# A cross-attention and ternary-weight feed-forward block on one core: the one-time part ahead of its row loop is put in another order, with three weight loads issued from ScalarE's queue

## The chip, the cores and the metric

The kernel runs on one core of a Trainium2 chip. The metric is the time of one execution on the device, in microseconds (us), as the median over several executions. Everything happens in one launch. The engines are TensorE (PE), VectorE (DVE), ScalarE (ACT) and GpSimd (POOL); SyncE (SP) issues DMAs.

## The reference

Eight rows (batch entries) of 512 tokens by 512 features pass through a gated cross-attention and a gated feed-forward. What matters of it:

```python
q = layernorm(x) @ Wq.T + bq          # 16 heads of 32
k = ctx @ Wk.T + bk                   # ctx: 64 tokens for each row
v = ctx @ Wv.T + bv
p = softmax(clip(masked(q k / sqrt(32)), -50, 50))
delta = layernorm(rs * ((p v) @ Wo.T + bo)) * gamma + beta
x1 = x + tanh(g_xattn) * delta
# bit_linear: activations rounded to 8 bits by their row maximum,
# weights rounded to -1, 0, 1 times their mean magnitude
gate = silu(bit_linear(layernorm(x1), gate_w, gate_b))      # 512 -> 2048
val = bit_linear(layernorm(x1), val_w, val_b)
out = x1 + tanh(g_ffn) * bit_linear(gate * val, out_w, out_b)   # 2048 -> 512
```

## The kernel before

The program is written engine by engine; every engine runs its list in order and waits on semaphores. A function `body(b, ...)` holds one row's stage: the feed-forward of row b, the attention of row a = b + 1 and the first layer norm of row c = b + 2, in four steps t of 128 tokens, each with four slots n. `rows` calls it for b = -1 (named FIRST), 0, a loop over 1 to 5, 6 and 7. Ahead of `rows` every engine has a one-time part. The one-time part and `body(-1)` together, the prologue, do this:

- **One-time part.** PE transposes Wk, Wv, the cleaned context, Wq and Wo (`transposes`), and makes keys and values of all rows in fp32 (`projected`, four products for keys, four for values). Wq and Wo are split into a high and a low f16 part (`highs` on ACT, `lows` on DVE) after scaling by a power that comes from their largest magnitude. That maximum is found by `largest` (over the free axis) and then `largest_of_all` (`partition_all_reduce` on POOL, line 696), five times: Wq, Wo, the query bias, the keys, the values. `scale_up` on DVE turns it into a factor. DVE adds the biases to keys and values and replaces non-finite numbers (`clean`, lines 1343 to 1347); ACT makes the high part of the keys, DVE the low (line 1453); both go to a scratch tensor in DRAM, from where `load_keys` fetches a row's keys.
- **The first row's normed input** is transposed on PE (`first_h_transpose`). For all later rows, ACT and POOL make a high and a low half (`h_high`, `h_low`) in one buffer, `both16[0]`, and a DMA transposes them (`h_T`). The attention's output does the same by `c_high`, `c_low`, `c_T` with two buffers, in every row, the first one too.
- **Ternary weights.** `gate_w`, `val_w` and `out_w` (n = 0, 1, 2), in four chunks each of 1 MB (`load_w`), get their sum of magnitudes on ACT (`sum_abs`, line 744), a total on PE (`weight_total`), a scale on DVE (`weight_scale`), rounding (`round_w` on ACT, line 750, or `weight_round` on DVE), clipping on DVE (`weight_clip`), transposes on PE (`weight_transpose`, eight groups through four PSUM banks) and a copy out of PSUM (`weight_copy`, on ACT or DVE).
- **`body(-1)`** has the queries of row 0 (`query`, ACT reads them out in three operations, DVE makes the low halves in `q_low`) at t = 0, the scores and exponentials (`scores`, `exps`, `bound`) at t = 1, weighted values (`weighted`, `attention_out`) at t = 2, and at t = 3 the output product (`project`), the new x and its rounding (`statistics`, `new_x`, `x1_stats`, `input_scale`, `round_input`). The first product of `gate_val` in `body(0)` (line 1542) is the first work of the regular feed-forward.

The order on SyncE is by hand, too. In the stage of row -1:

```python
if b is FIRST and t == 2:
    sp.wait_ge(s_wtr, W_GROUPS)
    for i in range(W_CHUNKS - 1):
        load_w(2, i)
```

## Time and profile before

| what | value |
|---|---|
| median of three executions | 789.41 us (789.35 to 790.25) |
| the profiled execution | 790.48 us |
| its span, first to last instruction | 788.6 us |
| mean granted TensorE clock | 0.965 |
| busy: PE, DVE, ACT, POOL | 706.3, 627.2, 531.9, 315.9 us |
| first feed-forward product starts at | 148.12 us |

The profile gives for each instruction its start and its length. A releaser is what ended the idle time ahead of an instruction. PEclk is the granted clock of TensorE as a share of 2.4 GHz, so 0.50 is 1.2 GHz. Start times below are from the span's start.

### The profile page before, as it was taken

To read this page: it belongs to the slowest core of one execution; us is meant where nothing else is said; L and a number is where in the kernel's file an instruction comes from. 1 tells how busy PE (TensorE), PEld (TensorE's weight loads), DVE (VectorE), ACT (ScalarE), POOL (GpSimd) and SP (SyncE) were. 2 spreads that over 40 slices of the span, in tenths; PEclk is the share of its full clock that TensorE was granted. 3 is DMA by queue.
4 is the path that set the end of the run, shared out by engine and by line. 5 is a ranking of instruction groups with operands and counts; after the bars stand their busy time and mean duration, and the time that the engine had idled before them with its cause. 6 is when DMAs were issued, how large, how long until landed. Compare 5 with 4: busy or idle time off the path is not lost.

```text
span 788.6 us, 13489 instructions
## 1 busy us (share of the span) xinstructions
PE 706.3 (90%) x4214; PEld 337.3 (43%) x4214; DVE 627.2 (80%) x1297; ACT 531.9 (67%) x691; POOL 315.9 (40%) x485
## 2 busy tenths in 40 slices
PE   4586755778999999999999999999999999999997
PEld 4342332333444444444444444444444544454443
DVE  6787959389777987798779877987788787778885
ACT  3356866676856885679567865796579657856554
POOL 5100133332455345444454445444634552354340
PEclk9798786799999999999999999999999999999999
DMA  8482276511354426432643354335433543243412
GB/s 293 136 319 84 87 225 138 138 29 41 82 118 96 100 57 133 96 81 69 126 103 80 83 119 105 76 80 120 112 73 80 112 103 67 55 81 81 95 41 67
DMA packets 181182, 82.36 MB, mean 104 GB/s; under 512 B 160262, under 2 KB 160518, under 8 KB 180507
## 3 DMA queue, kind: packets, MB, share of 16 engines
q1 hardware_dynamic: 181146, 81.93, 42.5%
q8 instruction: 18, 0.29, 0.2%
q14 instruction: 18, 0.14, 0.1%
HBM read 39.41 MB, written 10.51 MB: 63 GB/s over the span
## 4 chain that ended last, share of the span: by engine, by line
PE 44%; DVE 29%; issue 10%; ACT 7%; DMA 6%; POOL 3%; SPq 0%; DVEq 0%; POOLq 0%; ACTq 0%
PE psum L1576 17%; PE psum L1542 12%; PE psum L1567 7%; DMA arena<-arena 4%; DVE psum L1106 2%; PE psum L1546 2%; ACT arena L853 2%; DVE delta L1164 1%; DVE stats L1145 1%; DVE arena L1111 1%; DVE stats L1061 1%; DVE xmax L1191 1%; DVE delta L1173 1%; DVE stats L1179 1%; PE psum L1603 1%
## 5 line engine op out<-in xcount | busy, mean ns | idle before, releaser
L1542 PE MATMUL psum<-ternary,xqT 128*128 128x512 f16 x1024 | 260.3, 381 | 3.6 <-DVE xqT L1136 2.5
L1542 PEld LDWEIGHTS psum<-ternary,xqT 128*128 128x128 f16 x1024 | 98.0, 98 | 122.9 <-issue 5.7
L1567 PE MATMUL psum<-ternary,arena 128*128 128x512 f16 x496 | 121.6, 379 | 1.7 <-DMA arena<-arena 1.7
L612 POOL TENSOR_TENSOR rstd<-var_e,minus_half 128x1 f32<-128x1 f32 x64 | 39.8, 623 | 200.3 <-DVE var_e L1157 109.9
L790 ACT ACTIVATE arena<-psum,dequant 128x512 f32<-128x512 f32 x128 | 86.5, 680 | 47.2 <-PE psum L1546 47.1
L1576 PE MATMUL psum<-wo_hi,arena 128*128 128x512 f16 x256 | 84.8, 394 | 9.2 <-DMA arena<-arena 8.2
L1576 PE MATMUL psum<-arena,wq_hi 128*128 128x512 f16 x256 | 77.9, 386 | 7.7 <-ACT arena L844 6.8
L1119 DVE TENSOR_REDUCE hmax<-arena 128x1 f32<-128x1024 f32 x64 | 77.6, 1213 | 0.8
L798 ACT ACTIVATE arena<-arena,round_c,hscale 128x1024 f32<-128x1024 f32 x62 | 73.6, 1237 | 2.1 <-DVE hscale L1131 2.0
L1546 PE MATMUL psum<-bias_parts,inv_rows 128*128 128x512 bf16 x192 | 73.0, 380 | 0.0
L830 ACT ACTIVATE arena<-arena,round_c 128x1024 f16<-128x1024 f32 x62 | 70.9, 1144 | 0.3
L651 POOL TENSOR_TENSOR arena<-arena 128x512 f16<-128x512 f32 x28 | 39.1, 1398 | 76.7 <-ACT arena L780 70.0
L1567 PEld LDWEIGHTS psum<-ternary,arena 128*128 128x128 f16 x496 | 46.5, 98 | 54.5 <-issue 3.8
L1106 DVE SCALAR_TENSOR_TENSOR psum<-psum,dequant,valb_b 128x512 f32<-128x512 f32 x64 | 48.2, 753 | 18.8 <-PE psum L1542 18.8
L1111 DVE TENSOR_TENSOR arena<-psum,arena 128x512 f32<-128x512 f32 x64 | 44.3, 692 | 13.3 <-ACT arena L790 11.7
L1114 DVE SCALAR_TENSOR_TENSOR arena<-psum,dequant,arena 128x512 f32<-128x512 f32 x64 | 46.3, 745 | 9.5 <-ACT arena L790 9.0
L1576 PE MATMUL psum<-wo_lo,arena 128*128 128x512 f16 x128 | 50.4, 393 | 0.0
L1576 PE MATMUL psum<-arena,wq_lo 128*128 128x512 f16 x128 | 49.3, 385 | 0.0
L1623 PE MATMUL psum<-vcur,arena 128*64 128x66 f32 x1024 | 39.5, 235 | 10.1 <-DVE arena L1219 4.1
L1145 DVE BATCH_NORM_STATS2 stats<-psum 128x6 f32<-128x512 f32 x32 | 22.3, 696 | 31.6 <-PE psum L1576 31.6
L853 ACT ACTIVATE arena<-psum,scur 128x512 f32<-128x512 f32 x64 | 46.5, 774 | 1.3 <-PE psum L1604 0.8
L806 ACT ACTIVATE arena<-x_both,round_c,xscale 128x512 f32<-128x512 f32 x32 | 26.1, 815 | 29.4 <-DVE xscale L1201 29.2
(192 smaller groups left out, 1286.1 us busy)
## 6 DMA issues: line engine op xcount, KB each, us to landing
arena<-in_x SPq DMA_DIRECT2D x64, 256.0 KB, 2.8
out<-arena SPq DMA_DIRECT2D x31, 256.0 KB, 2.3
arena<-in_L_ffn_gate_w SPq DMA_DIRECT2D x4, 1024.0 KB, 10.3
arena<-in_L_ffn_out_w SPq DMA_DIRECT2D x3, 1024.0 KB, 7.9
ternary<-in_L_ffn_val_w SPq DMA_DIRECT2D x2, 1024.0 KB, 10.7
kcur<-k_scratch SPq DMA_DIRECT2D x64, 32.0 KB, 2.2
arena<-arena SPq DMA_TRANSPOSE x106, 3.0
ternary<-in_ctx SPq DMA_DIRECT2D x1, 1024.0 KB, 5.5
```

The costliest lines, as they stand in the source:

```text
L790: A.activation(gs[:, t % 2, n * CW:(n + 1) * CW], psG[n % 2], ACT.Silu, scale=dequant[:, t, 0:1]).then_inc(silu_done.sem, 1)
L798: A.activation(gs[:, t % 2, cols], gs[:, t % 2, cols], ACT.Identity, scale=hscale[:, t:t + 1], bias=round_c[:, 0:1]).then_inc(hq_ready.sem, 1)
L830: A.activation(hid16[:, cols], gs[:, t % 2, cols], ACT.Identity, bias=round_c[:, 2:3]).then_inc(h16_ready.sem, 1)
L853: A.activation(probs[:, j, :], psA[(j + 1) % 2][:], ACT.Exp, scale=scur[:, 0:1], bias=scur[:, 1:2]).then_inc(p_ready.sem, 1)
L1106: V.scalar_tensor_tensor(out=psV[n % 2], in0=psV[n % 2], scalar=dequant[:, t, 1:2], in1=valb_b[:, n * CW:(n + 1) * CW], op0=ALU.mult, op1= ...
L1111: V.tensor_tensor(part, psV[n % 2], part, ALU.mult).then_inc(hid_ready.sem, 1)
L1114: V.scalar_tensor_tensor(out=part, in0=psV[n % 2], scalar=dequant[:, t, 1:2], in1=part, op0=ALU.mult, op1=ALU.mult).then_inc(hid_ready.sem, 1)
L1119: V.tensor_reduce(hmax[:, t, h:h + 1], gs[:, t % 2, h * F // 2:(h + 1) * F // 2], AX, ALU.max, apply_absolute_value=True).then_inc(hm_read ...
L1542: ins = M.matmul(ps[:], xqT[:, t % 2, k, :], w[:, k, cols], start=(k == 0), stop=(k == KC - 1 and not biased))
L1546: ins = M.matmul(ps[:], inv_rows[:, t % 2, :], bias_parts[:, at:at + CW], start=False, stop=True)
L1567: ins = M.matmul(psO[:], hidT[t % 2][:, k, :], wo2[:, k, :], start=(k == 0), stop=(k == FC - 1))
L1576: ins = M.matmul(ps[:], lhsT, rhs, start=(n == 0), stop=(n == len(pairs) - 1))
```

## The change

It touches the prologue, and in every row the buffers ahead of the DMA transposes. In parts:

1. The five maxima over partitions are found by a PE transpose of the column, a DVE maximum of the row and a PE product with ones. POOL's `partition_all_reduce` is gone.
2. All four tiles of row 0 have places of their own (`x0`) and are loaded early.
3. ACT, not DVE, adds the key bias. ACT sums all magnitudes of `gate_w` and `val_w` in the one-time part; the gate chunks are rounded in `body(-1)` at t = 0, transposed after the scores at t = 1.
4. Row 0's keys and values are fetched from SBUF, not from the scratch in DRAM.
5. Row 0's attention output is transposed on PE (`first_c_transpose`), and split by ACT and DVE.
6. The projection scales, and rounding and clipping of `val_w`, stand on DVE at the end of t = 1, ahead of half of the gate copies.
7. In all rows the normed input uses both buffers `both16[t % 2]`, with a semaphore each.
8. Three of the four `out_w` loads are issued by ACT after the gate copy, not by SP.

The core of the diff. The list of SP (and the place of `x0`):

```diff
+        x0 = [xa[:, 0, :], xa[:, 1, :], room(4)[:, 0:D], room(4)[:, D:2 * D]]
...
-                sp.dma_start_transpose(hT_both[:, :, t * P:(t + 1) * P], both16[0]).then_inc(hT_loaded.sem, 16)
+                sp.dma_start_transpose(hT_both[:, :, t * P:(t + 1) * P], both16[t % 2]).then_inc(hT_loaded[t % 2].sem, 16)
...
-                    if b is FIRST and t == 2:
-                        sp.wait_ge(s_wtr, W_GROUPS)
-                        for i in range(W_CHUNKS - 1):
-                            load_w(2, i)
+                    if b is FIRST and t == 1:
+                        normed_x(c, 2)
...
             load_w(1, 0)
+            load_w(1, 1)
             sp.wait_ge(s_pe, N_ACT)
-            load_w(1, 1)
             load_w(1, 2)
```

POOL, and in ACT the buffers of the loop, then `c_high`, then what ACT does at t = 0, at t = 1 behind the exponentials, and in the one-time part:

```diff
-            def largest_of_all(n):
-                pool.wait_ge(s_amax1, n + 1)
-                G.partition_all_reduce(amax[:, n:n + 1], amax1[:, n:n + 1], P,
-                                       bass.bass_isa.ReduceOp.max).then_inc(s_amax, 1)
...
             def h_high(row, t):
-                if t == 2:
-                    wait(act, cT_loaded[0], row - 1, 16 * (NT // 2))
-                else:
-                    last, u = ahead(row, t, -1)
-                    wait(act, hT_loaded, last, 16 * (u + 1))
                 if row is FIRST + 2 and t == 0:
                     act.wait_ge(s_vmax, KC // 2)
+                elif row is FIRST + 2 and t >= 2:
+                    wait(act, hT_loaded[t % 2], row, 16)
+                elif t >= 2:
+                    wait(act, cT_loaded[t % 2], row - 1, 16 * (NT // 2))
+                else:
+                    wait(act, hT_loaded[t % 2], row - 1, 16 * (NT // 2))
...
+                    if b is FIRST:
+                        act.wait_ge(s_c0_tr, t + 1)
+                        A.copy(cT_hi[:, :, t * P:(t + 1) * P],
+                               first_c_bank(t).rearrange("p (k n) -> p k n", k=KC)).then_inc(s_c0_hi, 1)
+                        return
...
+                        if b is FIRST and t == 0:
+                            round_w(0, n)
...
+                        if b is FIRST:
+                            for i in range(W_CHUNKS // 2):
+                                round_w(1, i)
+                            for g in range(W_GROUPS // 2):
+                                weight_copy(0, g)
+                            act.wait_ge(s_wtr, W_GROUPS)
+                            for i in range(W_CHUNKS - 1):
+                                A.dma_start(raw_w[2][i], out_w[i * P:(i + 1) * P, :]).then_inc(s_wt[2][i], 16)
...
+            for m in range(KC):
+                i = N_ACT + N_QO + m
+                act.wait_ge(s_pe, i + 1)
+                A.activation(kv_raw[:, (m // 2 + 1) % 2, m % 2 * D:(m % 2 + 1) * D], bank[i % SETUP_BANKS],
+                             ACT.Identity, bias=bk_c[:, m:m + 1]).then_inc(s_kraw, 1)
+                if m % 2:
+                    first_h_high(2 + m // 2)
+            for c in range(W_CHUNKS):
+                sum_abs(0, c)
+            for c in range(W_CHUNKS - 1):
+                sum_abs(1, c)
             act.wait_ge(s_up, 4)
             A.activation(k_cut[:, 0, :], kT_all, ACT.Identity, scale=up[:, 3:4]).then_inc(s_khi, 1)
+            sum_abs(1, W_CHUNKS - 1)
```

DVE: the low half of the first attention output, the end of t = 1, the end of t = 0, the maxima, and the end of the one-time part:

```diff
+                def first_c_low(t):
+                    dve.wait_ge(s_c0_hi, t + 1)
+                    cols = slice(t * P, (t + 1) * P)
+                    V.tensor_tensor(cT_lo[:, :, cols], first_c_bank(t).rearrange("p (k n) -> p k n", k=KC),
+                                    cT_hi[:, :, cols], ALU.subtract).then_inc(s_c0_lo, 1)
...
                     if b is FIRST and t == 1:
-                        for i in range(NPAIR // 2):
+                        for i in range(NPAIR // 4):
                             bound(i)
+                        projection_scales()
+                        for i in range(NPAIR // 4, NPAIR // 2):
+                            bound(i)
+                        for i in range(W_CHUNKS // 2, W_CHUNKS):
+                            weight_round(1, i)
+                        for i in range(W_CHUNKS // 2):
+                            weight_clip(1, i)
...
                     if b is FIRST and t == 0:
                         values_up()
+                        for i in range(W_CHUNKS):
+                            weight_clip(0, i)
+                        weight_scale(1)
+                    if b is FIRST and t == 1:
                         dve.wait_ge(s_wcopy, W_GROUPS // 2)
...
+            def row_max(n):
+                dve.wait_ge(s_amaxT, n + 1)
+                V.tensor_reduce(row_max_at[:, n:n + 1], row_bank, AX, ALU.max).then_inc(s_rmax, 1)
...
+                if i == KC:
+                    row_max(3)
+                if i == KC + 2:
+                    weight_scale(0)
                     scale_up(3)
...
+            x_stats(1, 0)
+            row_max(4)
+            q_low(0, 0)
+            q_low(0, 1)
+            x_shift(1, 0)
+            weight_sum(1)
             rows(dve, body)
```

PE: the maxima; the start of t = 3; t = 2 behind `weighted(i)`; t = 0 behind `query(1)`; the end of t = 1; the one-time part:

```diff
+            def largest_in_a_row(n):
+                if n:
+                    pe.wait_ge(s_up, n)
+                pe.wait_ge(s_amax1, n + 1)
+                M.transpose(row_bank, amax1[:, n:n + 1], eye[:]).then_inc(s_amaxT, 1)
+            def largest_to_all(n):
+                pe.wait_ge(s_rmax, n + 1)
+                M.matmul(all_max[:, n:n + 1], ones[0:1, :], row_max_at[:, n:n + 1], start=True,
+                         stop=True).then_inc(s_amax, 1)
...
+                        if b is FIRST and t == 3:
+                            pe.wait_ge(s_c0_lo, NT)
+                            for g in range(SETUP_BANKS):
+                                weight_transpose(1, g)
                         if not (t == 2 and att):
                             project(*nxt)
...
+                            if b is FIRST and i:
+                                first_c_transpose(i - 1)
...
+                        if b is FIRST and (t, i) == (0, 1):
+                            largest_in_a_row(4)
+                            largest_to_all(4)
+                            weight_total(1)
...
+                    if b is FIRST and t == 1:
+                        pe.wait_ge(s_free_dve, N_QO + N_KV - KC)
+                        for g in range(W_GROUPS):
+                            weight_transpose(0, g)
...
             for r in range(KC):
                 product(projected(lambda k: ctxT_all[:, k, r * P:(r + 1) * P], lambda k: wvT[:, k, :]))
-                if r == 0:
-                    weight_total(0)
+            largest_in_a_row(3)
+            largest_to_all(3)
+            weight_total(0)
             rows(pe, body)
```

## Rows read from the trace of the kernel before

**Rows 1.** Busy time in stretches: length, PE, PEld, DVE, ACT, POOL; PEclk, DMA share, GB/s

```profile
0.00:148.10 148.10, 91.38 (x515) 52.06 (x516) 107.99 (x189) 88.42 (x107) 36.62 (x58) 0.83 0.57 179
207.00:287.70 80.70, 78.85 (x480) 36.67 (x481) 66.86 (x145) 58.38 (x79) 38.55 (x58) 1.00 0.44 99
```

**Rows 2.** Who waited for whom, 210 to 700 us: total, times, longest

```profile
DVE stats L1061 <- DMA arena<-in_x: 14.3, 5, 3.0
```

**Rows 3.** Timeline of PE in the prologue: start, length, instruction, idle before it and releaser

```profile
33.38 0.77 PE L1520 MATMUL psum<-eye,arena 128*128 128x128 f32 x4
33.99 7.03 PE L1727 MATMUL psum<-ternary 128*128 128x512 f32 x16
...
65.01 0.59 PE L1576 MATMUL psum<-arena,wq_hi 128*128 128x512 f16 x2
...
77.14 1.03 PE L1576 MATMUL psum<-arena,wq_hi 128*128 128x512 f16 x2 [6.79 <-ACT arena L844]
...
92.35 2.04 PE L1512 MATMUL psum<-eye,arena 128*128 128x128 f16 x16 [2.47 <-ACT ternary L756]
...
112.67 3.46 PE L1623 MATMUL psum<-vcur,arena 128*64 128x66 f32 x64 [1.63 <-DVE arena L1219]
124.32 0.59 PE L1576 MATMUL psum<-wo_hi,arena 128*128 128x512 f16 x1 [8.19 <-DMA arena<-arena]
...
148.12 1.02 PE L1542 MATMUL psum<-ternary,xqT 128*128 128x512 f16 x4 [1.03 <-issue]
```

**Rows 4.** Timeline of DVE in the prologue

```profile
67.44 0.15 DVE L1356 TENSOR_SCALAR amax<-amax 128x1 f32<-128x1 f32 x1 [5.31 <-POOL amax L696]
...
68.08 0.69 DVE L1343 TENSOR_SCALAR ternary<-arena 128x1024 f32<-128x1024 f32 x1
...
72.73 2.35 DVE L1453 SCALAR_TENSOR_TENSOR ternary<-ternary,up 128x2048 f16<-128x2048 f32 x1
...
76.13 1.28 DVE L1416 TENSOR_TENSOR arena<-psum,delta 128x512 f32<-128x512 f32 x2
...
78.43 4.62 DVE L1044 TENSOR_SCALAR arena<-arena 128x2048 f32<-128x2048 f32 x4
...
83.21 0.69 DVE L1086 TENSOR_TENSOR arena<-arena 64x512 f16<-64x512 f32 x1
...
96.56 2.48 DVE L1056 TENSOR_SCALAR ternary<-psum 128x1024 f16<-128x1024 f16 x4
...
123.19 0.15 DVE L1325 TENSOR_TENSOR rs_down<-amax 128x1 f32<-128x1 f32 x1
...
125.21 1.53 DVE L1339 TENSOR_TENSOR arena<-arena,bo_parts 128x512 f32<-128x512 f32 x1
...
129.25 2.18 DVE L1044 TENSOR_SCALAR arena<-arena 128x2048 f32<-128x2048 f32 x1
131.35 0.69 DVE L1145 BATCH_NORM_STATS2 stats<-psum 128x6 f32<-128x512 f32 x1
...
151.37 0.69 DVE L1061 BATCH_NORM_STATS2 stats<-arena 128x6 f32<-128x512 f32 x1 [3.54 <-DMA arena<-in_x]
```

**Rows 5.** Timeline of ACT in the prologue

```profile
69.73 6.05 ACT L750 ACTIVATE arena<-arena,round_c,wrec 128x2048 f32<-128x2048 f32 x3
76.30 0.78 ACT L844 ACTIVATE arena<-psum,bq_c,down_q 128x512 f32<-128x512 f32 x1 [0.52 <-DVE vmax L1457]
...
78.39 0.78 ACT L844 ACTIVATE arena<-psum,bq_c,down_q 128x512 f32<-128x512 f32 x1
```

**Rows 6.** Timeline of POOL at the projection scales and at the prologue's end

```profile
124.91 1.29 POOL L656 TENSOR_TENSOR arena<-arena 128x512 f16<-128x512 f32 x1 [8.24 <-ACT arena L863]
...
140.37 1.27 POOL L643 TENSOR_TENSOR arena<-delta,outb_b 128x512 f32<-128x512 f32 x1
145.93 1.16 POOL L651 TENSOR_TENSOR arena<-arena 128x512 f16<-128x512 f32 x1 [4.30 <-ACT arena L780]
```

**Rows 7.** Timeline of SP: start and length of a DMA's issue, what it moves

```profile
110.19 1.37 SPq L419 DMA_DIRECT2D arena<-in_L_ffn_out_w  x3
```

More of the change, by code:

```diff
@@ L428, in load_keys @@
             def load_keys(row):
-                wait_alone(sp, s_met_sp, sc_done, row - 1, NPAIR)
+                if row is not FIRST + 1:
+                    wait_alone(sp, s_met_sp, sc_done, row - 1, NPAIR)
+                keys = k_cut.rearrange("p two (m b t) -> p (two m) b t", m=KC, b=B) if row is FIRST + 1 else k_dram
                 for i in range(HPC):
@@ L673, in body @@
                         result(*ahead(b, t, -2))
-                    attend = att and t == 2
+                    attend = att and t == 2 and b is not FIRST
                     if attend:
@@ L761, in norm @@
                 wait(act, sh1, row, t + 1)
-                A.activation(xa[:, t % 2, :], xa[:, t % 2, :], ACT.Identity, scale=rstd[:, 0, t:t + 1],
+                tile = x0[t] if row is FIRST + 1 else xa[:, t % 2, :]
+                A.activation(tile, tile, ACT.Identity, scale=rstd[:, 0, t:t + 1],
                              bias=shift1[:, t:t + 1]).then_inc(h_ready.sem, 1)
@@ L856, in c_high @@
                 def c_high(t):
-                    last, u = ahead(a, t, -2)
-                    wait(act, cT_loaded[t % 2], last, 16 * (u // 2 + 1))
-                    if t == 0 and pre:
-                        wait(act, hT_loaded, c, 16 * 2)
+                    if b is FIRST:
[3 more added lines that the diff above has]
+                        return
+                    if t >= 2:
+                        wait(act, cT_loaded[t % 2], a, 16)
+                    elif pre:
+                        wait(act, hT_loaded[t % 2], c, 16)
+                    else:
+                        wait(act, hT_loaded[t % 2], a, 16 * (NT // 2))
                     wait(act, c_ready, a, t + 1)
@@ L966, in _ @@
             first_h_high(0)
+            for t in range(2, NT):
+                norm(0, t)
             highs(1, wo_hi)
@@ L1216, in attention_out @@
                     last, u = ahead(a, t, -2)
-                    wait(dve, cl_ready, last, u + 1)
+                    if b is FIRST and t >= 2:
+                        dve.wait_ge(s_c0_tr, t - 1)
+                    elif b is FIRST + 1 and t < 2:
+                        dve.wait_ge(s_c0_tr, t + 3)
+                    else:
+                        wait(dve, cl_ready, last, u + 1)
                     wait(dve, den_ready, a, t + 1)
@@ L1582, in query @@
                     elif m == 0:
-                        wait(pe, hT_loaded, a, 16 * NT)
+                        for i in range(2):
+                            wait(pe, hT_loaded[i], a, 16 * NT // 2)
                     if m == 1:
@@ L1626, in weighted, with first_c_transpose @@
                     ins.then_inc(pv_done.sem, 1)
+                def first_c_transpose(t):
+                    wait(pe, c_ready, 0, t + 1)
+                    if t >= 2:
+                        pe.wait_ge(s_c0_lo, t - 1)
+                    for k in range(KC):
+                        ins = M.transpose(first_c_bank(t)[:, k * P:(k + 1) * P], c_tok[:, t % 2, k * P:(k + 1) * P],
+                                          eye[:])
+                    ins.then_inc(s_c0_tr, 1)
                 def project(row, t):
-                    wait(pe, cT_loaded[t % 2], row, 16 * (t // 2 + 1))
+                    if row is FIRST + 1:
+                        pe.wait_ge(s_c0_lo, t + 1)
+                    else:
+                        wait(pe, cT_loaded[t % 2], row, 16 * (t // 2 + 1))
                     rows_t = slice(t * P, (t + 1) * P)
```

219 lines of the change are left out of this document (94 added, 125 removed).

## The prediction

> **What bounds the kernel now.** I read the stretches of busy time first, then the timeline of each engine over the prologue, then the chain of waits. In the loop TensorE is the bound: a row takes 80.70 us, and PE is busy for 78.85 of them at PEclk 1.00 [rows 1]. Ahead of the first feed-forward product at 148.12 it is not: PE is busy for 91.38 us of 148.10, DVE for 107.99, and PEclk averages 0.83. So the change must earn its time before 148 us, or in the 1.85 us of PE idle time that each row of the loop has.
>
> In the prologue the chain goes from engine to engine. DVE waits 5.31 us for POOL's maximum over the keys [rows 4]. PE waits 6.79 us ahead of the third query product, and 8.19 us for a DMA transpose ahead of the output product [rows 3]. DVE waits 3.54 us for a tile of x, whose load was held on SP behind the last transposes of the normed input [rows 4]. The change attacks each of these. What it puts in their place is the question, so I followed each engine's new list in order. All start times below are on the old trace's scale.
>
> **Up to the values.** The first two maxima leave POOL and cost PE and DVE a few operations of 0.1 to 0.2 us, so the factor for Wq is ready near 24.5 instead of 28. But ACT now does `norm` of tiles 2 and 3, which needs DVE to have finished the low half of Wq, ahead of `highs` of Wo. I place the last high part near 34.7 and the first key product at 33.9, which is where it already stands: 33.99 [rows 3]. Nothing is won. Sixteen fp32 passes take 7.03 us and make two products, so the eight products take 28.1 us, with 1.3 us of transposes between: end at 63.3. PE is idle for some 2.3 us just before. An idle time of 2.47 us is followed in the trace by 16 transposes in 2.04 us, those at 83 us having taken half of that, so after it the engine ran at 1.2 GHz [rows 3]. With the first 4 us at half rate the end is 65.3. Both ends stay open; I take 65.3, the nearer row. The old end is 65.01, where the first query product starts.
>
> **To the end of the one-time part.** `row_max(3)` on DVE waits for a transpose that PE issues only behind all value products, so DVE starts cleaning values at 65.8 (before: 68.08 [rows 4], behind 5.31 us of waiting). From there DVE works without a gap. From 68.08 to 76.13 it cleaned, cut the keys (2.35) and took a maximum, so cleaning a half and its maximum is 5.7 us. The list: 5.7 for the first half, 1.3 for the bias of two value products (1.28 by its row), 1.5 for three scales and a sum of 0.15 to 0.6 us each, 5.7 for the second half, 2.5 for the keys' low part and a maximum, 1.4 for x statistics, 2.8 for two `q_low` of two operations of 0.69 each, 0.3 for a shift and `weight_sum(1)` [rows 4]. That is 21.2 us: 87.0. Low parts of keys come later than before by 7 us, which the shorter fetch from SBUF covers: they are needed by the scores, near 100.
>
> **The new wait.** PE's list has `weight_total(1)` between the second and the third query, and it waits for `weight_sum(1)`, the last item of DVE's one-time part. So the third query cannot start before 87.3; it started at 77.14 [rows 3]. Queued behind it are query 3, the scores and all weight transposes. PE has been idle for some 7 us, as before at 77.14, so the product is slow: 12 matmuls at 1.2 GHz, 4.9 us, end 92.2. ACT then takes 2.1 us for a query (78.39 less 76.30), rounds a gate chunk in 2.0 (a third of 6.05), and takes 2.1 for the last query [rows 5]: 98.5. DVE: 1.4 for `q_low`, 1.6 for the values' scale: 101.5. Before, DVE had done this by 96.56 [rows 4]. Behind it stand four gate clips, which the old order had done in DVE's time at 78.43: 4.6 us [rows 4], then a scale, statistics, POOL's root and the shift, 2.7: 108.8.
>
> **The end of t = 1 on DVE.** Four `bound`, 2.5 us by the row of the same shape at 68.08 (0.69, 0.62 from start to start); projection scales; rounding two chunks of `val_w`, two operations each of the clip's shape, 4.8; two clips, 2.3; four copies, 2.5. The projection scales took 6.06 us from 123.19 to 129.25. In them a subtraction of 128x512 took 1.53 us, beside a POOL operation that runs from 124.91 to 126.20, against 0.69 of the same kind elsewhere [rows 4, 6]. In the new list POOL has nothing to do then, so I take 4.3 and keep 6.06 for the range. The Trainium skill, SBUF — State Buffer, section "SBUF: two separate sides", says that an operation of the vector engine with two inputs in SBUF and one of GpSimd that reads there lock each other out for a whole instruction. By that rule the 4.3 holds, by the row as it stands the sum would be 1.7 us longer; the trace agrees with the rule, in that 1.53 us. Sum: 108.8 + 2.5 + 4.3 + 4.8 + 2.3 + 2.5 = 125.2.
>
> `weighted(1)` waits for those copies, since it writes banks 0 and 1, so 125.2 is where the attention output starts to flow. ACT is not later: exponentials, two chunks (2.0 each) and four copies end near 119.
>
> **Row 0's output.** First statistics and tile 0, 2.1 us. Then PE alternates: a transpose (four in 0.77), a `weighted` (half of 3.46, 1.7), twice, a second transpose between [rows 3]; then DVE's 0.9, the last transpose 0.8, ACT's 0.6, DVE's 0.7. At 1.2 GHz that ends at 135.0, at full rate at 133.5; I take 134.5. What is removed here is real: the 8.19 us of waiting and four DMA transposes. But PE waits for all four low halves, then does four groups of `val_w` transposes (8 in 0.5 at full rate, half of what 16 took at 92.35 over two: 2.1) before `project`. That has 13 matmuls; four take 1.02, at 0.22 each [rows 3]: 2.8. DVE's statistics start at 139.6. Before: 131.35 [rows 4]. That is 8.3 later.
>
> **What is given back.** From 131.35 to the arrival of x at 151.37 the old kernel took 20.0 us, of which POOL was idle for 4.30 on an ACT copy that waited for a transpose: one buffer for all tiles [rows 4, 6]. With two buffers this wait is gone. POOL ends the residual at 141.64, 10.3 us behind the statistics; add the low half, 1.16; the transpose's issue and the load end 4.3 us behind it (151.37 less 147.09). Sum 15.7. ACT's list (three sums, six copies, a norm) releases `round_input` only 0.7 later, inside this. So x arrives at 139.6 + 15.7 = 155.3, 3.9 later than before. PE's first feed-forward product is later by about 4, too, and DVE sets the pace until 200. From there on nothing is shorter or longer.
>
> **The title's edit.** SP issued the three loads in 1.37 us [rows 7]. On ACT the same stands near 119, and ACT next has to act at 128. It is covered by 9 us; without that cover it costs 1.4. The 3 MB are wanted by `sum_abs(2)` near 134. I price it at 0. Double buffers in the loop: 0, by the first rival's argument below.
>
> The span is then 788.6 + 3.9 = 792.5, the profiled execution 790.48 + 3.9 = 794.4. That execution lies 1.1 above the median shown, so the median goes to 793.3.
>
> **Rivals.**
> - *The loop pays.* DVE waited five times, 14.3 us in all, for x at a row's start, a wait of the same kind as the 3.54 above [rows 2]. The second buffer lets that load go 3 us earlier in each of six rows. It is a gain only as far as PE's 1.85 us per row shrink. If half returns, 5.5 us: 787.8. It decides the sign from 0.65 us a row on, and makes the kernel measurably faster from 0.95. Against it: PE runs without a gap through that place, and its gaps stand elsewhere. Chance 0.2 for faster, with an earlier start of t = 1 than I found counted in.
> - *No difference.* PE stays at full rate for the first key product (2.0 us) and for the third query (2.3): 789 to 791. Chance 0.19.
> - *Much slower.* PE falls to 1.2 GHz in the pause before 134.5. Weight transposes and `project` take 4.9 us more: 798.2. The old output product also started behind an idle time. Chance 0.09.
> - *The forecast*, 791.0 to 797.5: chance 0.52.
> - That the change doesn't do what it says I see no place for: every removed wait is removed.
>
> **How the numbers follow.** A measurement of this kernel can tell about 0.2%, 1.6 us, from no change. The forecast's case is slower almost throughout (its lowest end is at the bound), the much slower one wholly: slower 0.60, same 0.20, faster 0.20. The range leaves out half of the faster case and the worst of the slow one: 787.5 to 797.5; the forecast's own is 791.0 to 797.5.
>
> **What the new profile would show.** No POOL all-reduce; key products from about 34, in the first of which PEclk is 0.5; DVE's cleaning of values at about 66; a PE idle time of some 7 to 9 us that ends at 87 with a releaser on DVE (`weight_sum`); DVE idle from 87 to 94; gate copies on DVE at 123; the first statistics of a product at 140, the first feed-forward product at about 152; rows of 80.7 us. Wrong I would be if that PE wait ended near 80, or if the row got shorter by half a microsecond; and if `project` started before 132.

## The result and the profile after

| what | before | after |
|---|---|---|
| median, us | 789.83 (789.35 to 790.62, 4 runs) | 795.57 (794.53 to 796.80, 4 runs) |
| ratio of after to before | | 1.0072, 95% interval 1.0054 to 1.0090 |
| the profiled execution, its span | 790.48, 788.6 | 796.80, 794.9 |
| mean granted clock | 0.965 | 0.961 |
| first product of `project` read by DVE | 131.35 | 140.95 |
| the tile of x that DVE waits for arrives | 151.37 | 157.10 |
| first feed-forward product | 148.12 | 155.62 |

The changed kernel is slower by 5.7 us. The forecast was slower by 3.9 us (793.3), with 787.5 to 797.5 as the range.

The stretches of busy time of the changed kernel, once for the part ahead of the feed-forward and once for a row of the loop (columns as in [rows 1]):

```profile
0.00:156.00 156.00, 100.11 (x548) 56.82 (x549) 105.21 (x194) 92.08 (x111) 27.16 (x49) 0.81 0.51 165
213.00:293.70 80.70, 78.92 (x482) 36.68 (x480) 66.76 (x145) 58.00 (x79) 38.60 (x59) 1.00 0.43 97
```

In a stretch as long as the one in [rows 1], 80.70 us, PE is idle for 1.78 us, as before 1.85. The row of the loop has its old length: from the store of a tile to that of the same tile of the next row SP takes 80.8 us in both kernels (376.02 to 456.85 before, 382.32 to 463.16 after). The loss is all in the first line. POOL works there 27.2 us and not 36.6, DVE 105.2 and not 108.0: the change does take work away. It takes longer all the same, since the engines wait for each other more. Who waited for whom in the loop (216 to 706 us) has not changed either, next to [rows 2]:

```profile
DVE stats L1072 <- DMA arena<-in_x: 14.5, 5, 3.0
```

PE's timeline over the prologue (lines of the changed kernel: L1798 keys and values, L1622 queries and `project`, L1523 `weight_total`, L1558 `weight_transpose`, L1670 `weighted`), next to [rows 3]:

```profile
32.89 8.69 PE L1798 MATMUL psum<-ternary 128*128 128x512 f32 x16 [2.28 <-DVE wo_lo L1400]
...
82.03 0.58 PE L1535 MATMUL psum<-row_max,ones 1*128 1x1 f32 x2 [3.20 <-DVE row_max L1383]
85.19 0.59 PE L1523 MATMUL psum<-wsum,ones 128*128 128x1 f32 x2 [2.57 <-DVE wsum L1027]
85.64 1.01 PE L1622 MATMUL psum<-arena,wq_hi 128*128 128x512 f16 x2
...
115.40 4.05 PE L1558 MATMUL psum<-eye,arena 128*128 128x128 f16 x32 [7.77 <-ACT ternary L750]
...
124.63 1.89 PE L1670 MATMUL psum<-vcur,arena 128*64 128x66 f32 x32 [3.23 <-DVE ternary L1063]
...
134.52 0.38 PE L1558 MATMUL psum<-eye,extra 128*128 128x128 f16 x4 [1.45 <-issue]
...
136.56 1.06 PE L1558 MATMUL psum<-eye,ternary 128*128 128x128 f16 x8
```

The third query starts at 85.64 where it started at 77.14 [rows 3]. It stands behind the broadcast of the fifth maximum (82.03) and `weight_total(1)` (85.19), and both wait for DVE, with POOL nowhere in it. The 8.19 us of waiting for a DMA transpose ahead of `project` are gone, as the change meant.

DVE's timeline, next to [rows 4]:

```profile
63.81 0.28 DVE L1383 TENSOR_REDUCE row_max<-psum 1x1 f32<-1x128 f32 x1 [5.46 <-PE psum L1530]
...
93.00 0.69 DVE L1097 TENSOR_TENSOR arena<-arena 64x512 f16<-64x512 f32 x1 [7.87 <-ACT arena L846]
...
97.07 0.69 DVE L1097 TENSOR_TENSOR arena<-arena 64x512 f16<-64x512 f32 x1 [2.68 <-ACT arena L846]
...
99.96 5.58 DVE L1051 TENSOR_SCALAR arena<-arena 128x2048 f32<-128x2048 f32 x4
...
122.10 2.48 DVE L1063 TENSOR_SCALAR ternary<-psum 128x1024 f16<-128x1024 f16 x4
...
133.72 0.69 DVE L1243 TENSOR_TENSOR arena<-psum,arena 128x512 f16<-128x512 f32 x1 [0.77 <-ACT arena L858]
...
140.95 0.70 DVE L1156 BATCH_NORM_STATS2 stats<-psum 128x6 f32<-128x512 f32 x1 [6.54 <-PE psum L1622]
...
157.10 0.69 DVE L1072 BATCH_NORM_STATS2 stats<-arena 128x6 f32<-128x512 f32 x1 [0.58 <-DMA arena<-in_x]
```

Three waits carry the loss: 7.87 us at 93 for the late third query, 2.68 us for the fourth, and 6.54 us ahead of 140.95 for PE's transposes and product. POOL and ACT at the places that matter, next to [rows 6] and [rows 7]:

```profile
99.74 1.31 POOL L665 TENSOR_TENSOR arena<-arena 128x512 f16<-128x512 f32 x1 [16.87 <-ACT arena L776]
...
151.17 1.15 POOL L665 TENSOR_TENSOR x_both<-arena,x_both 128x512 f16<-128x512 f32 x1
```

```profile
119.48 1.35 ACTq L923 DMA_DIRECT2D arena<-in_L_ffn_out_w  x3
120.88 0.62 ACT L776 CAST x_both<-arena 128x512 f16<-128x512 f32 x1 [2.52 <-issue]
127.80 0.59 ACT L858 CAST arena<-psum 128x512 f16<-128x512 f32 x1 [6.30 <-PE psum L1681]
```

The three loads cost ACT 1.35 us of issuing, and it is idle for 6.30 us soon after.

### The profile page after: what moved, and what is told of

It is laid out like the page before. It is cut to its first block, busy times and chain, and to the rows that moved or that the text cites. A ratio compares the mean times of both kernels' runs of the same rounds, so it can differ in the third digit from the quotient of the medians.

```text
span 794.9 us, 13515 instructions
## 1 busy us (share of the span) xinstructions
PE 713.9 (90%) x4245; PEld 342.2 (43%) x4245; DVE 625.0 (79%) x1302; ACT 533.1 (67%) x695; POOL 306.1 (39%) x476
## 4 chain that ended last, share of the span: by engine, by line
PE 49%; DVE 28%; issue 9%; ACT 6%; DMA 4%; POOL 3%; DVEq 0%; POOLq 0%; ACTq 0%; SPq 0%
PE psum L1622 18%; PE psum L1588 12%; PE psum L1613 7%; PE psum L1798 4%; DMA arena<-x_both 2%; PE psum L1592 2%; DVE psum L1117 2%; ACT arena L851 2%; DVE stats L1156 2%; DVE delta L1175 1%; DVE xmax L1202 1%; DVE stats L1190 1%; DVE stats L1072 1%; DVE delta L1184 1%; PE psum L1650 1%
## 5 line engine op out<-in xcount | busy, mean ns | idle before, releaser
L626 POOL TENSOR_TENSOR rstd<-var_e,minus_half 128x1 f32<-128x1 f32 x64 | 40.0, 625 | 208.9 <-DVE var_e L1168 116.6
L1622 PE MATMUL psum<-wo_hi,arena 128*128 128x512 f16 x256 | 83.7, 389 | 1.0 <-issue 1.0
L1622 PE MATMUL psum<-arena,wq_hi 128*128 128x512 f16 x256 | 79.2, 392 | 1.6 <-DMA arena<-x_both 1.4
L620 POOL TENSOR_TENSOR rstd<-var_e,minus_half 128x1 f32<-128x1 f32 x32 | 18.1, 566 | 88.8 <-DVE var_e L1080 88.8
L1622 PE MATMUL psum<-arena,wq_lo 128*128 128x512 f16 x128 | 50.0, 390 | 0.0
L1622 PE MATMUL psum<-wo_lo,arena 128*128 128x512 f16 x128 | 49.8, 389 | 0.0
L842 ACT ACTIVATE arena<-psum,bq_c,down_q 128x512 f32<-128x512 f32 x32 | 24.8, 775 | 33.9 <-PE psum L1622 25.9
L1670 PE MATMUL psum<-vcur,arena 128*64 128x66 f32 x1024 | 38.9, 231 | 7.1 <-DVE ternary L1063 3.2
```

Source lines behind the costliest of these rows:

```text
L1622: ins = M.matmul(ps[:], lhsT, rhs, start=(n == 0), stop=(n == len(pairs) - 1))
```

## The experiments

Edits are against the changed kernel, and ratios against the kernel before, each with its 95% interval. The changed kernel's own is 1.0072. The kernel before was measured again with each group of runs and had medians of 788.1 to 789.8 us, so small differences between runs are to be read from the ratios, 0.001 being 0.8 us. Key products take one of two times in different executions of one and the same list, as the experiment with work ahead of the keys shows; so starts are compared with the fourth `row_max` on DVE as zero where two profiles differ there (63.8 or 62.2 us).

**The wait named in the prediction.** PE's total of val_w's sums, and the broadcast of the fifth maximum that stands in front of it, go behind the last query.

```diff
 if b is FIRST and (t, i) == (0, 1):
     largest_in_a_row(4)
+if b is FIRST and (t, i) == (0, 3):
     largest_to_all(4)
     weight_total(1)
```

> PE's broadcast of the fifth maximum and its total of the val weights are moved behind the fourth query product; all else as in the changed kernel. My account (the third query product is held by the total, and with it the query copies, scores and gate clips): the third query starts near 79 instead of 85.6, ACT reads it out from about 86 instead of 90.9 (its norm of the next row's first tile, which waits for DVE until 85, is then the limit), and everything up to the first feed-forward product moves 5 us earlier: ratio to before about 1.001 (790.6 us). Rival, that DVE's and ACT's lists bind here anyway: at most 1.5 us is won, ratio above 1.005. If the ratio is above 1.0035 my account of the place is wrong by more than half.

Measured: 788.90 us, ratio 0.9987 (0.9973 to 1.0000). DVE:

```profile
86.30 0.69 DVE L1097 TENSOR_TENSOR arena<-arena 64x512 f16<-64x512 f32 x1 [2.76 <-ACT arena L846]
...
133.99 0.70 DVE L1156 BATCH_NORM_STATS2 stats<-psum 128x6 f32<-128x512 f32 x1 [6.53 <-PE psum L1622]
...
150.20 0.69 DVE L1072 BATCH_NORM_STATS2 stats<-arena 128x6 f32<-128x512 f32 x1 [0.78 <-DMA arena<-in_x]
```

The 7.87 us in front of the low halves are 2.76. Seen from the fourth `row_max` the statistics come at 71.8 and not 77.1, x at 88.0 and not 93.3: 5.3 us, and the median falls by 6.7. The third query starts at 77.08 there and runs at full rate, and what ends DVE's 2.76 us is ACT's list. This one place in PE's list accounts for the loss of the whole change, and the rest of the change is then worth about 1 us, by the interval 0 to 2. The run moves two operations and doesn't part them: by the rows of the changed kernel the broadcast alone would have let the third query go no earlier than 82.4, the total made it 85.64.

**The order behind the attention output.** `project` of tile 0 goes ahead of all transposes of val_w. In the changed kernel four of their eight groups stand in front of it (a group is eight transposes).

```diff
 if b is FIRST and t == 3:
-    pe.wait_ge(s_c0_lo, NT)
-    for g in range(SETUP_BANKS):
-        weight_transpose(1, g)
 project(*nxt)
 if b is FIRST and t == 3:
-    for g in range(SETUP_BANKS, W_GROUPS):
+    pe.wait_ge(s_c0_lo, NT)
+    for g in range(W_GROUPS):
         weight_transpose(1, g)
```

> PE does row 0's first output product ahead of all val weight transposes instead of behind four of them. The product's statistics then start on DVE 2.5 us or more earlier (138.5 or less instead of 140.95). My account: ACT's list of sums, copies and the rounding of the input, which ended at 148.3 together with DVE's scale, becomes the limit, so only about 1.5 us of it shows at the load of the next x and at the end: ratio about 1.0055. Rival, the statistics are the limit to the end: 2.5 to 4 us, ratio 1.002 to 1.004. Rival, nothing there binds: ratio 1.0072.

Measured: 792.25 us, ratio 1.0037 (1.0021 to 1.0053). DVE:

```profile
134.16 0.70 DVE L1156 BATCH_NORM_STATS2 stats<-psum 128x6 f32<-128x512 f32 x1 [1.50 <-PE psum L1622]
...
152.97 0.69 DVE L1072 BATCH_NORM_STATS2 stats<-arena 128x6 f32<-128x512 f32 x1 [1.26 <-DMA arena<-in_x]
```

The wait of 6.54 us is 1.50, so the statistics come 5.2 us earlier by the zero above, but x only 2.6. The 5.2 us hold the clock as well as the order: the product follows PE's last transpose of the attention output at once and runs at full rate (131.15, 0.38 us for a matmul, where the changed kernel has 0.63 at 137.41). The rest is lost behind ACT's list, which still has three sums and six copies ahead of `round_input`: ACT works without a pause from 131.35 and rounds at 145.13. The ratio is the one that was set down for the rival, 1.002 to 1.004; it came so since both the gain in front (2.5 us expected) and what is left of it at x (1.5) had been put too low, and ACT's list does bind. PE's first feed-forward product (150.81) comes 3.2 us earlier by the zero above, and the median gains 3.3.

**The clock in that place.** PE does six products into a bank that `project` overwrites, in its idle time ahead of the transposes.

```diff
 if b is FIRST and t == 3:
+    for _ in range(6):
+        M.matmul(psA[0][:], wo_hi[:, 0, 0:P], wo_hi[:, 0, :], start=True, stop=True)
     pe.wait_ge(s_c0_lo, NT)
```

> Edit: between its last transpose of row 0's attention output and the first transposes of val_w, PE does six fp16 products of 128x512 (0.22 us each at full rate) on a bank that project overwrites; nothing else changes. In the changed kernel PE stands idle for 1.45 us there (and 1.06 just before), and then runs the transposes and half of project at 1.2 GHz: the first statistics on DVE come 6.5 us behind its last low half, not 4.9 as predicted. Theory (the idle stretches put the clock down): with work in that gap transposes and project run at full rate, the statistics wait becomes about 5 us, x arrives some 1.1 to 1.6 us earlier, ratio to before near 1.0055. Rival (these small transposes are slow for another reason, such as their weight loads): the wait stays at 6.5, ratio 1.0072.

Measured: 793.65 us, ratio 1.0063 (1.0045 to 1.0081). PE, PEclk and DVE:

```profile
131.32 1.46 PE L1711 MATMUL psum<-wo_hi 128*128 128x512 f16 x6
132.89 0.40 PE L1558 MATMUL psum<-eye,extra 128*128 128x128 f16 x4
...
134.24 0.61 PE L1558 MATMUL psum<-eye,ternary 128*128 128x128 f16 x8
```

PEclk, in stretches as in [rows 1] (PE alone), twice in the changed kernel and once here:

```profile
134.00:135.00 1.00, 0.48 (x9) 1.00 0.00 0
135.30:138.60 3.30, 3.30 (x26) 0.52 0.02 5
...
132.80:137.50 4.70, 4.55 (x44) 1.00 0.01 3
```

```profile
137.69 0.70 DVE L1156 BATCH_NORM_STATS2 stats<-psum 128x6 f32<-128x512 f32 x1 [4.86 <-remote]
...
153.76 0.69 DVE L1072 BATCH_NORM_STATS2 stats<-arena 128x6 f32<-128x512 f32 x1 [1.51 <-DMA arena<-in_x]
```

The fourth group of transposes takes 0.61 us where it took 1.06, and the wait is 4.86, the 4.9 of the prediction. (`remote` stands where the profile names no releasing instruction; in the other runs it is PE's product.) In the changed kernel the granted clock is still full when the transposes start at 134.52, and falls to 1.2 GHz from about 135 to 138.5, which takes in most of the transposes and the first part of the product. With work in the 1.45 us of idle time it doesn't fall: that gap cost 1.7 us. Seen from the fourth `row_max` x comes 1.7 us earlier, too (153.76 less 62.21). The ratio moves by 0.0009, inside both intervals; the profile shows the gain, the median alone would not.

**The edit of the title.** The loads go back to SyncE's queue.

```diff
-act.wait_ge(s_wtr, W_GROUPS)
-for i in range(W_CHUNKS - 1):
-    A.dma_start(raw_w[2][i], out_w[i * P:(i + 1) * P, :]).then_inc(s_wt[2][i], 16)
 ...
+if b is FIRST and t == 2:
+    sp.wait_ge(s_wtr, W_GROUPS)
+    for i in range(W_CHUNKS - 1):
+        load_w(2, i)
```

> The three output weight loads go back to SP's queue, at t = 2 of the first stage, as in the kernel before; the rest of the changed kernel stays. They are then issued behind SP's transpose of the next row's tile 1, near 125 instead of 119.5. My account: the sums of them begin on ACT at 133.6, so some 8 us are left for 3 MB and the end moves by less than 0.8 us either way: ratio 1.006 to 1.0085. Rival, the title's edit pays: the sums wait for the loads or the x loads queue behind them, 2 us or more slower, ratio above 1.0095.

Measured: 796.55 us, ratio 1.0078 (1.0056 to 1.0100). SP issues them between a load of x for the residual and the next tile:

```profile
121.35 1.37 SPq L430 DMA_DIRECT2D arena<-in_L_ffn_out_w  x3
```

The two ratios differ by 0.0006, far inside intervals of 0.002 each way: no difference is shown. The profile has a small one. Without the loads, ACT casts the next half of the normed input at 116.63 and not at 120.88, and POOL's `h_low` then falls on one of DVE's clips of val_w, POOL first:

```profile
117.33 1.99 POOL L669 TENSOR_TENSOR x_both<-arena,x_both 128x512 f16<-128x512 f32 x1 [10.99 <-ACT x_both L780]
```

```profile
118.22 2.18 DVE L1052 TENSOR_SCALAR extra<-extra 128x2048 f32<-128x2048 f32 x1
```

The same clip takes 1.22 us in the changed kernel (119.83). Seen from the fourth `row_max` (62.19) the statistics are 0.7 us later than in the changed kernel, x is 0.3 and the first feed-forward product (154.60) 0.6 later. So in the profiles the loads on ACT's queue keep two operations apart, by chance of the order, and that comes to 0.6 us at most.

**The second buffer.** The normed input goes through one buffer again, with the waits that go with it.

```diff
-sp.dma_start_transpose(hT_both[:, :, t * P:(t + 1) * P], both16[t % 2])...
+sp.dma_start_transpose(hT_both[:, :, t * P:(t + 1) * P], both16[0])...
 def h_high(row, t):
-    elif row is FIRST + 2 and t >= 2:
-        wait(act, hT_loaded[t % 2], row, 16)
+    elif t % 2:
+        wait(act, hT_loaded[0], row, 16 * (t // 2 + 1))
+    elif row is FIRST + 2:
+        wait(act, hT_loaded[1], row, 16)
...
```

`h_high` and `h_low` write `both16[0]` for every tile, and the waits of `c_high` are changed to match.

> Edit: the second buffer for the normed input is taken back (all four tiles of a row through one buffer, with the waits that go with it), the rest of the change stays. The prediction's term: the second buffer takes away 4.30 us of waiting before the second tile of x arrives, so one buffer would cost 4.3 us once: ratio near 1.0126. Theory after reading the changed kernel's trace: tile 2's transpose lands near 151.1 there and ACT wants the buffer at 149.07, so ACT is held 2.0 us, but POOL is busy until 151.2 anyway, so x comes only 0.5 us later: ratio 1.0078. Rival (the loop gains from the second buffer, hidden in the changed kernel by something else): rows of the loop become longer than 80.70 us, 1 us each would make the ratio 1.015.

Measured: 795.71 us, ratio 1.0081 (1.0064 to 1.0099). ACT at the second half of that stage, DVE at the arrival of x, a stretch of the loop, and DVE's wait in the loop:

```profile
153.12 0.62 ACT L778 CAST arena<-arena 128x512 f16<-128x512 f32 x1 [2.48 <-DMA arena<-arena]
```

```profile
159.78 0.69 DVE L1074 BATCH_NORM_STATS2 stats<-arena 128x6 f32<-128x512 f32 x1 [2.20 <-DMA arena<-in_x]
```

```profile
213.00:293.70 80.70, 78.60 (x476) 36.73 (x481) 66.70 (x144) 58.11 (x79) 38.60 (x59) 1.00 0.43 97
```

```profile
DVE stats L1074 <- DMA arena<-in_x: 14.4, 5, 3.0
```

ACT waits for a transpose again (2.48 us), and x comes 17.4 us behind the statistics (142.42) instead of 16.2: 1.2 us in this profile (of an execution 3.5 us above the median of its run), and 0.0009 in the ratio, 0.7 us, which is inside both intervals. The prediction had put 4.3 us on this buffer. In the loop nothing depends on it: a tile's stores stand 80.8 us apart here, too. It is where the clearest loss of the old list seemed to be [rows 6], and it is worth about 1 us in the new one, since POOL is busy with the residual until 151.2 anyway.

**Work ahead of the key products.** Ten fp32 passes, and in a later run four, on a bank that nobody reads, in PE's 2.28 us of idle time.

```diff
 pe.wait_ge(s_free_act, N_ACT)
+for _ in range(5):   # 2 in the later run
+    M.matmul(psO[:], wkT[:, 0, 0:P], ctxT_all[:, 0, :], start=True, stop=True)
 for m in range(KC):
```

> Five fp32 products of 512 columns whose result nobody reads are put on PE ahead of the first key product, into a free bank, to fill its idle time of 2.3 us there. In the changed kernel the first two key products take 8.7 us where a full clock gives 7.0. My account: PEclk is 1.0 for them, the value products end about 1.5 us earlier (62.1 instead of 63.5) and the whole chain behind moves by as much: ratio about 1.0055. Rival, the chain behind is set by DVE's cleaning or by ACT, not by the value products: ratio 1.0072.

> Edit: two fp32 products of 128x512 (four passes, near 0.45 us each) on PE ahead of the key products, on a bank nobody reads, in its idle time of 2.28 us there; ten passes in an earlier run ended 1.9 us too late. Theory (the pause decides the clock): four passes end near 32.3, the key products start at 32.9 as before and run at full rate in every execution, 7.1 us for the first 16 passes instead of 8.7; the fourth row_max comes at 62.2 and not 63.8. In some executions it was at 62.2 anyway, so the median gains 0.8 to 1.6 us against the changed kernel: ratio 1.0052 to 1.0062. Rival (a later product is at 1.2 GHz instead, or this work does not hold the clock): ratio 1.0072 or more and 63.8.

Measured: with ten passes 798.53 us, ratio 1.0102 (1.0076 to 1.0129); with four 793.97, ratio 1.0070 (1.0057 to 1.0083). PE with ten:

```profile
30.50 4.46 PE L1815 MATMUL psum<-ternary 128*128 128x512 f32 x10
34.80 7.03 PE L1798 MATMUL psum<-ternary 128*128 128x512 f32 x16
```

PE with four:

```profile
30.62 1.88 PE L1815 MATMUL psum<-ternary 128*128 128x512 f32 x4
32.80 7.13 PE L1798 MATMUL psum<-ternary 128*128 128x512 f32 x16 [0.30 <-DVE wo_lo L1400]
```

Both bring the key products to full rate, 7.0 to 7.1 us instead of 8.69. Ten passes overrun the gap by 1.9 us. That explains that nothing is won, but not that the median is 3 us above the changed kernel's (2.4 by the ratios, whose intervals overlap): its profile has the fourth `row_max` at 64.1, only 0.3 later. Four passes fit, the fourth `row_max` comes at 62.17 as expected, and still the ratio does not move measurably. One reason can be read in the run with both orders, whose list up to here is that of the changed kernel:

```profile
32.85 7.10 PE L1796 MATMUL psum<-ternary 128*128 128x512 f32 x16 [1.35 <-DVE wo_lo L1400]
```

There the idle time was 1.35 us, behind transposes that had run slower, and the key products ran at full rate by themselves. Of the eight profiles of lists that are the same up to here (the changed kernel's and those of seven edits further on), five have the first key products at about 7.1 us and three at 8.7 to 8.8, the changed kernel's among these. So the 1.6 us are there to win only in a part of the executions.

**Both orders together.**

> Both orders that won on their own: the total of val_w's sums behind the fourth query, and row 0's first output product ahead of the transposes of val_w. Alone they took 6.7 and 3.3 us off the changed kernel's median. If the two places lie one behind the other on the same path, they add: 795.6 - 6.7 - 3.3 = 785.6, ratio to before 0.995. If the first only moved the wait to where the second wins, the sum stays near 788.9, ratio 0.9987.

The two edits above, in one list. Measured: 788.73 us, ratio 0.9993 (0.9980 to 1.0007). They do not add. DVE:

```profile
129.97 0.70 DVE L1156 BATCH_NORM_STATS2 stats<-psum 128x6 f32<-128x512 f32 x1 [1.50 <-remote]
...
142.59 0.42 DVE L1147 TENSOR_SCALAR xqT<-psum 128x512 f16<-128x512 f16 x1 [5.24 <-PE psum L1603]
...
148.35 0.68 DVE L1072 BATCH_NORM_STATS2 stats<-arena 128x6 f32<-128x512 f32 x1
```

The statistics come 4.0 us earlier than with the first order alone (133.99), but the rounded input is late: DVE waits 5.24 us for its transpose, since ACT does its sums and copies from 127.65 to 140.95 without a pause before it rounds. PE's first feed-forward product starts at 147.53, 1.0 us earlier than with the first order alone (148.51). x is read at 148.35, 1.9 us earlier than there (150.20), but the last store of the profile only 1.0, as the first feed-forward product (see "The sum" below). The queue behind the new place is ACT's.

**The gate weight first.** Both orders, and on ACT and DVE the copies of the transposed gate weight ahead of the rounding and clipping of val_w; DVE's part of that goes between the attention outputs.

```diff
 # ACT, t == 1
+for g in range(W_GROUPS // 2):
+    weight_copy(0, g)
 for i in range(W_CHUNKS // 2):
     round_w(1, i)
-for g in range(W_GROUPS // 2):
-    weight_copy(0, g)
 # DVE, t == 1
-for i in range(W_CHUNKS // 2, W_CHUNKS):
-    weight_round(1, i)
-for i in range(W_CHUNKS // 2):
-    weight_clip(1, i)
 ...
 # DVE, t == 2, slot n
+if b is FIRST and t == 2 and n in (1, 2):
+    weight_round(1, n + 1)
+if b is FIRST and t == 2 and n == 3:
+    weight_clip(1, 0)
 # DVE, end of t == 2
+if b is FIRST and t == 2:
+    weight_clip(1, 1)
```

> As the run with both orders, and more: ACT copies the gate weight's transposed groups ahead of rounding val_w, DVE copies its four ahead of rounding and clipping two chunks of val_w (4.8 and 2.3 us), which go behind the attention outputs of row 0. If DVE's list in front of those copies is what row 0's attention output waits for, as the prediction says, it starts up to 7 us earlier; DVE then has to fit 7.1 us of val_w into the 10 us of t = 2, of which it is busy for 7, so I expect 3 to 4 us of it to stay: ratio 0.991. Rival (PE's scores, ACT or POOL set that time): no gain over the run with both orders.

Measured: 785.27 us, ratio 0.9951 (0.9935 to 0.9967). It beats both kernels, though by half of what was expected (0.991). DVE:

```profile
109.78 2.48 DVE L1063 TENSOR_SCALAR ternary<-psum 128x1024 f16<-128x1024 f16 x4
...
129.90 0.70 DVE L1156 BATCH_NORM_STATS2 stats<-psum 128x6 f32<-128x512 f32 x1 [1.32 <-remote]
...
147.05 0.69 DVE L1072 BATCH_NORM_STATS2 stats<-arena 128x6 f32<-128x512 f32 x1 [0.85 <-DMA arena<-in_x]
```

DVE's copies start 46.0 us behind the fourth `row_max` (63.79 here); with the first order alone it was 53.2 (115.39 less 62.21), in the changed kernel 58.3. So 7.2 us come from this edit, 5.1 from the first order. From the fourth `row_max` x comes at 83.3 us, in the changed kernel at 93.3: 10.0 us, the first feed-forward product (145.29) comes 10.3 us earlier, and the median falls by 10.3 (9.5 by the ratios). With the four passes ahead of the keys added:

> The fastest order so far (total behind the fourth query, output product ahead of val_w's transposes, gate weight's copies ahead of val_w's rounding; 785.3 us) and the two products ahead of the key products. If those take 0.8 to 1.6 us off the changed kernel, they take as much off here: ratio to before 0.993 to 0.994; if not, 0.995.

Measured: 785.58 us, ratio 0.9966 (0.9953 to 0.9978). No gain from them here either. In this profile they start at 31.40 and not at 30.62, end too late for the gap, and the fourth `row_max` stands at 62.39.

## Why the prediction was right, point by point

**The new wait.** Right in place, kind and size. The prediction had the third query at no earlier than 87.3 behind `weight_sum(1)`; it was 85.64, behind `wsum`, which that function makes. DVE's list of 21.2 us from the fourth `row_max` to that sum was 21.3 (63.81 to 85.14). The run that takes the total, with the broadcast in front of it, out of that place and changes nothing else gives back 6.7 us, so the cause is shown.

**Up to the values.** The key products start at 32.89 (33.9 predicted) and ran at 1.2 GHz for their first part, as assumed, but at a price of 1.66 us and not 2.0. With 0.6 us less between the products and behind them, the list was 2.0 us early at 63.81.

**What ate that lead.** At the last low half of the attention output, 134.4, the prediction's 134.5 holds, but by luck: the lead of 2.0 us is eaten by errors of the other sign. 0.3 us go at the third query's start, and 0.6 at the end, where the attention output took 9.9 us from DVE's last copy (124.49) and not 9.3. The largest is the third: the four gate clips took 5.58 us and not 4.6. They lie beside POOL's `h_low` at 99.74, which in the old order they did not. All clips on this tile in the changed kernel:

```profile
L1051 DVE TENSOR_SCALAR arena<-arena x8: 1214/1218/2176, 100.0 to 188.7; 128x2048 f32<-128x2048 f32 x8
```

One of them took 2.18 us, the median is 1.22: the difference is the 0.96 us that the group is too long. The run with the loads on SyncE shows the same pair, 2.18 us for another clip as soon as POOL's subtraction falls on it. The Trainium skill, SBUF — State Buffer, section "SBUF: two separate sides", says that a vector operation in a two-port performance mode and an operation of GpSimd lock each other out for a whole instruction. No row tells the mode of these clips; their 2.18 us beside POOL and 1.22 without it agree. The prediction used this section of the Trainium skill for a subtraction and got 4.3 us for the projection scales, which took 4.4 (109.31 to 113.70), but it did not look for POOL beside the clips.

**Statistics of the first product, the step that was mis-sized.** Four groups of transposes for 2.1 us and `project` for 2.8 were 4.9 us at full rate; it took 6.54 us, because behind the wait of 1.45 us the granted clock was 1.2 GHz from about 135 to 138.5. That is the mechanism of the "much slower" rival, at a third of its price (1.6 us and not 4.9), and it is most of the miss. The run with work in that gap measured it: 4.86 us.

**What is given back.** 15.7 us from the statistics to x were 16.15. The working behind it was right for POOL (10.3 us to the end of the residual, as predicted) and 0.45 short at the transpose and load. But its reason was wrong: the 4.3 us are not the second buffer's. With one buffer the same stretch is 17.4 us, so the buffer takes 1.2 of the 3.9 us between the old 20.0 and the new 16.15. Where the other 2.7 come from can be read on SP. Before, after, and with one buffer:

```profile
139.53 8.87 SPq L457 DMA_TRANSPOSE arena<-arena  x2
...
146.37 1.24 SPq L470 DMA_TRANSPOSE arena<-arena  x1
...
147.83 8.90 SPq L470 DMA_TRANSPOSE arena<-arena  x2
```

That is the transpose of tile 2, and it was issued 8.2 us behind the statistics before, and 5.4 in both new lists. In SP's list it stands behind the load of the last `out_w` chunk, which waits for all transposes of val_w. Before, these ended at 139.05, while POOL had finished the half to be transposed at 136.66; in the changed kernel half of them are done ahead of `project`, they end at 144.99, and the transpose waits for POOL alone (146.26). So the order in which PE takes val_w gives back twice as much here as the second buffer. This is read from rows; no run moves it by itself.

**The sum.** Statistics 1.35 later than predicted and 0.45 more to x make 1.8 us: x came 5.7 us later than before, not 3.9, and the medians differ by 5.7. That the numbers fit so well is in part luck, since x is not the whole path. PE's first feed-forward product came 7.5 us later and not "about 4", at 155.62 and not near 152: PE first does the whole second `project`, from 150.14 and at 1.2 GHz. The profiles show what that means for the end. In eight of the twelve, the changed kernel's among them, the last store on SP is issued 633.3 to 633.6 us behind that product, wherever x stands. In the other four, among them the kernel before, the run with one buffer and the one with work ahead of the transposes, the product has more room (634.1 to 634.9), and the store comes 631.5 to 631.8 us behind x (633.0 in the run with ten passes). So the later of the two sets the end: x in the old kernel, with the product 1.4 us ahead of its limit, and in the changed one the product, by a few tenths. The last stores are 6.3 us apart (782.86 and 789.14), a little more than the medians. This is a pattern over twelve profiles; no run moves the product alone.

**The title's edit** was priced at 0, and no difference is shown; its profile has 0.6 us, for another reason than the issue. **The loop rival** fell: the rows, their waits and PE's idle time are the same with one buffer and with two.

**Open.** Why ten passes ahead of the keys cost 3 us more than the changed kernel when its profile shows 0.3 us at the values (by its last store it is 1.3 us behind, and PE waits 1.82 us for a DMA transpose at 251.46 where the changed kernel waits 0.45); and what decides, in executions of the same list, whether the transposes at 28 us run slower and the key products behind them faster. Five profiles against three show a pattern, not a cause.

## What to carry to other kernels

When an engine's list is written by hand, find for each new wait what stands behind it on that engine: here a total that DVE first reads 20 us later (85.19 to `weight_scale(1)` at 105.46) was put in front of a product that everything needed next. Removed work (9 us less on POOL, a DMA round trip less) is worth nothing until the last of the lists that meet at the bound has shrunk; of the two orders that won 6.7 and 3.3 us alone, the pair won no more than the first, and the next engine's list had to be changed as well. And look at the granted clock of TensorE's work on the path behind its idle times: here the key products, the third query, the transposes at 115 us and the second `project` began at 1.2 GHz, and the transposes at 134 us fell to it on the way.

## What the hardware showed

- Behind an idle time of 1.45 us TensorE's granted clock stayed full for about half a microsecond of transposes and was then 1.2 GHz until about 138.5; eight fp16 transposes took 1.06 us there, and 0.61 us at a granted clock of 1.00 with six products in that gap, the rest of the list being the same.
- Identical instruction lists gave two courses at 27 to 42 us: 16 fp32 transposes in 3.6 us, 1.11 to 1.50 us of idle time, then 16 fp32 passes in 7.1; or 16 in 2.9 to 3.2, 2.0 to 2.3 us idle, and 8.7 to 8.8. The slower transposes end later and shorten the gap, and the total is the better one, by 1.6 to 1.7 us.
- A clip of 128x2048 fp32 on VectorE, from SBUF to SBUF, took 2.18 us beside a GpSimd subtraction, in the changed kernel and, at another clip, with the loads on SyncE; without GpSimd it took 1.22 us.
- Three 1 MB loads cost an issuing queue 1.35 us on ScalarE and 1.37 us on SyncE.
